# A macaron layer pair: step-0 projections among the last down tiles, six early down tiles, and the norm of the linear attention on ScalarE

**Profile.** The page is one execution under the profiler, slowest core; times in us unless marked ns, Lnnn a source line. Parts: engine busy times, 40 slices in busy tenths (PEclk is TensorE's granted clock), DMA queues, the critical chain, the costliest instruction groups (busy, mean ns, idle before and its releaser), DMA issues.

```text
span 2608.4 us, 36686 instructions; the slowest of 8 cores (2591.0 to 2608.4 us)
## 1 busy us (share of the span) xinstructions
PE 2516.6 (96%) x12384; PEld 1143.0 (44%) x12384; DVE 1631.3 (63%) x2248; ACT 633.9 (24%) x1090; POOL 74.5 (3%) x130
## 2 busy tenths in 40 slices
PE   6799999979999999999999999999999999999999
PEld 3344444434444444444444444444444444444444
DVE  5576566847776766666766666683244346666665
ACT  4212111444443111112611211251121121121120
POOL 0000000000000000000000000000000000000000
PEclk9899999989999999999999999999999999999999
DMA  8042212763336522324514322354011352432213
GB/s 204 1 73 49 41 33 41 119 91 60 65 62 86 77 39 39 41 33 57 94 18 68 49 41 33 43 92 60 17 25 33 65 87 50 67 49 41 33 25 129
DMA packets 204193, 151.92 MB, mean 58 GB/s; under 512 B 171248, under 2 KB 171376, under 8 KB 204016
## 3 DMA queue, kind: packets, MB, share of 16 engines
q0 software_dynamic: 30384, 90.19, 23.2%
q1 hardware_dynamic: 173632, 59.40, 11.5%
HBM read 189.41 MB, written 8.39 MB: 76 GB/s over the span
## 4 chain that ended last, share of the span: by engine, by line
PE 87%; DMA 3%; DVE 3%; issue 3%; ACT 2%; SPq 1%; DVEq 0%; ACTq 0%; POOLq 0%
PE P L329 39%; PE P L393 23%; PE P L462 5%; PE P L651 4%; PE P L639 4%; PE P L303 2%; PE P L312 2%; PE P L580 2%; PE P L616 2%; PE P L473 1%; DMA U<-U 1%; PE P L595 1%; DMA U<-gu_h 1%; SPq L1456 1%; DMA R<-x 1%
## 5 line engine op out<-in xcount | busy, mean ns | idle before, releaser
L393 PE MATMUL P<-U 128*128 128x512 bf16 x3072 | 676.3, 383 | 8.6 <-DVE U L1024 8.6
L329 PE MATMUL P<-XT,U 128*128 128x512 bf16 x2688 | 623.3, 380 | 9.4 <-DVE XT L951 7.2
L329 PE MATMUL P<-U 128*128 128x512 bf16 x2016 | 478.2, 380 | 1.3 <-ACT U L748 0.8
L393 PEld LDWEIGHTS P<-U 128*128 128x128 bf16 x3072 | 302.8, 99 | 377.6 <-issue 22.7
L1032 DVE SCALAR_TENSOR_TENSOR R<-P,R 128x1024 f32<-128x1024 f32 x256 | 311.4, 1217 | 249.1 <-PE P L393 249.1
L329 PEld LDWEIGHTS P<-XT,U 128*128 128x128 bf16 x2688 | 262.6, 98 | 330.2 <-issue 16.4
L329 PEld LDWEIGHTS P<-U 128*128 128x128 bf16 x2016 | 193.6, 98 | 245.2 <-issue 28.3
L744 ACT ACTIVATE SS<-P 128x512 f32<-128x512 f32 x168 | 100.3, 597 | 688.2 <-PE P L329 680.0
L1018 DVE TENSOR_TENSOR SS<-P,SS 128x1024 f32<-128x1024 f32 x168 | 204.8, 1223 | 62.9 <-PE P L329 62.9
L1010 DVE TENSOR_TENSOR U<-U,P 128x1024 bf16<-128x1024 bf16 x84 | 102.6, 1222 | 187.3 <-PE P L329 184.5
L462 PE MATMUL P<-U,XT 128*128 128x512 bf16 x768 | 181.6, 387 | 3.0 <-DVE U L1144 2.5
(11 more groups left out here) (93 smaller groups left out, 1646.1 us busy)
## 6 DMA issues: line engine op xcount, KB each, us to landing
U<-gu_h POOLq DMA_DIRECT2D x96, 512.0 KB, 7.8
U<-dn_h POOLq DMA_DIRECT2D x16, 1536.0 KB, 14.1
R<-x SPq DMA_DIRECT2D x16, 512.0 KB, 18.0
y<-R SPq DMA_DIRECT2D x16, 512.0 KB, 2.6
U<-wk_h POOLq DMA_DIRECT2D x2, 1024.0 KB, 8.7
U<-wv_h POOLq DMA_DIRECT2D x1, 2048.0 KB, 23.8
U<-wo_h POOLq DMA_DIRECT2D x1, 2048.0 KB, 18.3
U<-wv_h POOLq DMA_DIRECT2D x2, 1024.0 KB, 9.7
```

Source lines behind the costliest of these rows:

```text
L329: m = e.matmul(out, u(w0 + dc * 128, 128), mov(dc), start=start and dc == 0, stop=stop and dc == 3, skip_group_check=True)
L393: m = e.matmul(pr[:, half * 512:half * 512 + 512], u(hid(f, h, b) + (i % 4) * 128, 128), u(WD[f] + h * 1024 + half * 512, 512), start=h == ...
```

**Starting point.**

| | before |
|---|---|
| time, median of 3 | 2606.04 us (2605.65 to 2606.24) |
| the profiled execution, its own time / span of its slowest core | 2609.9 us / 2608.4 us |
| TensorE matmul busy | 2516.6 us (96%) |
| VectorE busy | 1631.3 us (63%) |
| ScalarE busy | 633.9 us (24%) |
| mean granted TensorE clock, by core | 0.989 to 0.993 |
| stage 0's first down tiles, 76.00 to 116.50 us | TensorE busy 27.80 of 40.50 us, clock 0.83 |
| last down tiles of stage 0 and step-0 projections, 480.30 to 545.78 us | TensorE busy 55.67 of 65.48 us, clock 0.96 |
| step 0 of the linear attention, 545.78 to 566.59 us | TensorE busy 17.01 of 20.81 us, clock 0.80 |

**Reference program.**

```python
# silu MLP, integer weights scaled by 1/127, hidden size 3072
def ffn(x, wg, wu, wd):
    return (silu(x @ wg.T) * (x @ wu.T)) @ wd.T
# linear attention, 16 heads of 64, phi = softplus + 1e-6, causal by a running state
#   kv += k^T v; z += k; out = (q kv) / (q z + 1e-6); then Wo
# layer 0
x = x + 0.5 * ffn0(layernorm(x))
x = x + linear_attention(layernorm(x), Wq, Wk, Wv, Wo)
x = x + 0.5 * ffn0(layernorm(x))
# layer 1
x = x + 0.5 * ffn1(layernorm(x))
x = x + softmax_attention(layernorm(x), Wq, bq, Wk, bk, Wv, bv)   # one head of 1024
x = x + 0.5 * ffn1(layernorm(x))
```

**Patch.**

- Stages 0, 2 and 3 run six down tiles of group 0 ahead of the quads, where there were eight. Stage 1 still runs none. The first quads wait for the operand sums in parts, behind their first two products.
- In stage 0 the normalising of tiles 8 to 15 on VectorE and their turns on TensorE are placed elsewhere; tile 12 is normalised beside the last unit and tiles 13 to 15 behind down tiles 0 to 2.
- The projections of step 0 (K, Q, V in two halves) stand behind down tiles 6, 7, 9, 10, 14 and 15 of group 3 of stage 0, in the two PSUM banks P6 and P7, and their softplus between the tiles' work on ScalarE and VectorE. K and Q of step 0 are turned behind 8 and 11 of the 13 norm tiles.
- In the linear attention ScalarE normalises the tiles of the next norm, behind the softplus of Q; their turns come behind those of K and Q of the next step. ScalarE also takes tiles 45 to 47.
- Sums and differences in stages 1 to 3 are formed some places earlier. In stage 3 the weight loads of chunks 1 to 3 wait for one more turn of the softmax probabilities each.

```diff
-SLAB = (((6144, 8192), (10240, 12288), (14336, 16384)),
+SLAB = (((8192, 6144), (10240, 14336), (12288, 16384)),
...
-QT, KT, QTK, KTK, V65 = 8192, 10240, 12288, 14336, 16384
+QT, KT, QTK, KTK, V65 = 8192, 9216, 10240, 11264, 12288
+LSET = 6176
...
-STEPS = [(s, 0) for s in ("k0", "k1", "q0", "q1", "v0", "v1")]
+
+STEP0 = ("k0", "k1", "q0", "q1", "v0", "v1")
+BEHIND0 = {6: "k0", 7: "k1", 9: "q0", 10: "q1", 14: "v0", 15: "v1"}
+STEPS = []
...
+    EARLY = (6, 0, 6, 6)
+
     def ffn_order(f):
 
 
         for j in range(12):
             yield (0, j // 2, j % 2) if f == 1 else (0, j % 6, j // 6)
-        if f != 1:
-            for i in range(8):
-                yield 0, i
+        for i in range(EARLY[f]):
+            yield 0, i
         for p in range(3):
             yield 0, p, 1, "q"
-        for i in range(0 if f == 1 else 8, NTL):
+        for i in range(EARLY[f], NTL):
...
-            return (None, None, 4, 5, 6, 7, None, None, None, 8, 9, 10, 11)[NUNIT[0][w]]
+            return (None, None, 4, 5, 6, 7, None, None, 8, 9, 10, 11, None)[NUNIT[0][w]]
...
-        e.wait_ge(S["v_bs"], 10 * f + (10 if g else 8))
+        if g:
+            e.wait_ge(S["v_bs"], 10 * f + 10)
         for s in range(2):
             ffn_freed(e, f, use + s)
             m2(s).then_inc(S["p_m2"], 1)
             m5(s).then_inc(S["p_m5"], 1)
             if k:
                 e.wait_ge(S["v_w2"], 2 * k - 1 + s)
+            if n == 0:
+                e.wait_ge(S["v_bs"], 10 * f + 4)
             m1(s).then_inc(S["p_m1"], 1)
+        if n == 0:
+            e.wait_ge(S["v_bs"], 10 * f + 8)
...
+                if f == 0 and w[0] == 3 and w[1] in BEHIND0:
+                    pe_proj(e, BEHIND0[w[1]], 0)
...
+        if t == 0 and kind in STEP0:
+            return 6 + STEP0.index(kind) % 2
...
-        for i, kind in enumerate(("k0", "k1", "q0", "q1", "v0", "v1")):
-            proj(kind, 0)
         for t in range(15):
             proj("k0", t + 1)
+            if t == 0:
+                e.wait_ge(S["v_res"], 63)
             scores(t, 0)
...
-            if f == 0 and NUNIT[0][w] in (1, 7, 12):
+            if f == 0 and NUNIT[0][w] in (1, 6, 11):
 
                 for i in range(4):
-                    act_rs(e, {1: 4, 7: 8, 12: 12}[NUNIT[0][w]] + i)
+                    act_rs(e, {1: 4, 6: 8, 11: 12}[NUNIT[0][w]] + i)
...
                 act_rs(e, 47)
+                act_apply(e, 47)
...
+                if f == 0 and BEHIND0.get(i + 1, "v")[0] != "v":
+                    act_ex(e, BEHIND0[i + 1], 0)
+                    act_ln(e, BEHIND0[i + 1], 0)
...
             ln("q1", t + 1)
+            if t >= 2:
+                act_apply(e, 32 + t - 2)
             if t < 14:
                 sb_copy(t)
...
+            if f == 0:
+                for k in (i - 1, i):
+                    if BEHIND0.get(k, "v")[0] != "v":
+                        (dve_fin if k < i else dve_mn)(e, BEHIND0[k], 0)
...
-            if un in (4, 5, 6, 7, 9, 10, 11, 12):
-                i = un + (4 if un < 8 else 3)
+            if 3 <= un <= 6 or 8 <= un <= 11:
+                i = un + (5 if un < 7 else 4)
                 e.wait_ge(SX[i], 16)
                 dve_stats(e, i)
-            if un in (8, 9):
-                dve_apply(e, 2 * un - 8)
-                dve_apply(e, 2 * un - 7)
-            if 6 <= un <= 8:
-                dve_sum_x(e, f, 0, un - 6)
+            if un in (7, 8, 9, 10, 12):
+                dve_apply(e, min(un + 1, 12))
+            if un in (5, 6, 7):
+                dve_sum_x(e, f, 0, un - 5)
...
         if f == 1:
-            if 7 <= un <= 9:
-                dve_sum_x(e, f, 0, un - 7)
-            elif un == 10:
-                dve_sum_x(e, f, 1, 0)
-            elif un == 11:
-                dve_sum_x(e, f, 1, 1)
-                dve_sum_x(e, f, 1, 2)
-            elif un == 12:
-                dve_diff_x(e, f, 1, 0)
-                dve_diff_x(e, f, 1, 1)
+            if 5 <= un <= 7:
+                dve_sum_x(e, f, 0, un - 5)
+            elif 8 <= un <= 10:
+                dve_sum_x(e, f, 1, un - 8)
+            elif un >= 11:
+                dve_diff_x(e, f, 1, un - 11)
...
-        if f == 0 and i < 4:
-            dve_apply(e, 12 + i)
-        j = i - 4 if f == 0 else i - 1
-        if 0 <= j < 3:
-            dve_sum_x(e, f, 1, j)
-        if f == 0 and i == 7:
+        if f == 0 and i < 3:
+            dve_apply(e, 13 + i)
+        if f == 0 and i == 4:
+            dve_sum_x(e, f, 1, 0)
+            dve_sum_x(e, f, 1, 1)
+        elif f == 0 and i == 5:
+            dve_sum_x(e, f, 1, 2)
             dve_diff_x(e, f, 1, 0)
             dve_diff_x(e, f, 1, 1)
-        elif f and i in (4, 5):
-            dve_diff_x(e, f, 1, i - 4)
-        if i in ((8, 9) if f == 0 else (6, 7)):
-            dve_diff_x(e, f, 0, i % 2)
+        elif f and i < 3:
+            dve_sum_x(e, f, 1, i)
+        elif f and i < 5:
+            dve_diff_x(e, f, 1, i - 3)
+        if i in (8, 9) if f == 0 else i in (5, 6):
+            dve_diff_x(e, f, 0, i - (8 if f == 0 else 5))
...
             mn("k0", t + 1)
-            if t >= 2:
-                dve_apply(e, 32 + t - 2)
             den(t, 0)
             fin("k0", t + 1)
...
                     e.wait_ge(S["p_q1"], 32)
+                    if h:
+                        e.wait_ge(S["d_pt"], 16 * (12 + h))
...
-        turns(16, 29)
-        for t in range(-1, 16):
+        turns(16, 24)
+        turn_k(0)
+        turns(24, 27)
+        turn_q(0)
+        turns(27, 29)
+        for t in range(16):
+            if t < 15:
+                turn_kq(t + 1)
             if t >= 2:
                 turns(32 + t - 2, 32 + t - 1)
-            if t < 15:
-                turn_kq(t + 1)
             if 0 <= t < 2:
                 turns((29, 31)[t], (31, 32)[t])
```

More of the change, by code:

```diff
@@ L180, in xn_there @@
         p, i = n // 16, n % 16
-        if p in (1, 3, 4):
-            e.wait_ge(S["a_xn"], 16 * (1, 3, 4).index(p) + i + 1)
+        if 1 <= p <= 4:
+            e.wait_ge(S["a_xn"], 16 * (p - 1) + i + 1)
         else:
-            e.wait_ge(S["v_xn"], 16 * (0, 2, 5).index(p) + i + 1)
+            e.wait_ge(S["v_xn"], 16 * (0, 5).index(p) + i + 1)
     def x_there(e, n):
@@ L430, in step_freed @@
     def step_freed(e, kind, t):
+        if t == 0 and kind in STEP0:
+            s = STEP0.index(kind)
+            if s < 2:
+                e.wait_ge(S["v_w2"], 42)
+            else:
+                e.wait_ge(S["v_sp"], s - 1)
+            return
         if kind[0] == "o" and t >= 14:
@@ L451, in step_freed, with pe_proj @@
             e.wait_ge(S["v_wo"], 2 * t3 + int(k[1]) + 1)
+    def pe_proj(e, kind, t):
+        w, sem = {"k": (WK, "w_k"), "q": (WQ, "w_q"), "v": (WV, "w_v")}[kind[0]]
+        half = int(kind[1])
+        step_freed(e, kind, t)
+        e.wait_ge(S[sem], 16 if sem == "w_v" else 32)
+        x_there(e, 16 + t)
+        for dc in range(8):
+            m = e.matmul(bank(step_bank(kind, t)),
+                         XT[:, dc * T + t * 128:dc * T + t * 128 + 128],
+                         u(w + dc * 1024 + half * 512, 512), start=dc == 0, stop=dc == 7)
+        m.then_inc(S["p_v" if kind[0] == "v" else "p_q"], 1)
     def pe_l0(e):
         def proj(kind, t):
[L456 to L465, removed]
+            pe_proj(e, kind, t)
         def wo(kind, t):
@@ L484, in scores @@
             for k, pr in enumerate(GROUPS[g]):
-                o = (t % 2) * 1024 + pr * 128
+                o = (t % 2) * LSET + pr * 128
                 for par in range(2):
@@ L508, in heads @@
                 o = k * 132
-                e.matmul(bank(6 + m3 % 2)[:, o:o + 130], u(QT + (t % 2) * 1024 + pr * 128, 128),
+                e.matmul(bank(6 + m3 % 2)[:, o:o + 130], u(QT + (t % 2) * LSET + pr * 128, 128),
                          u(SBD + pr * 130, 130), start=True, stop=False,
@@ L518, in heads @@
                     m = e.matmul(bank(3)[:, k * 129:k * 129 + 129],
-                                 u(KTK + (t % 2) * 1024 + pr * 128, 128), u(v, 129),
+                                 u(KTK + (t % 2) * LSET + pr * 128, 128), u(v, 129),
                                  start=True, stop=True)
             m.then_inc(S["p_os"], 1)
-        for i, kind in enumerate(("k0", "k1", "q0", "q1", "v0", "v1")):
-            proj(kind, 0)
         for t in range(15):
             proj("k0", t + 1)
+            if t == 0:
+                e.wait_ge(S["v_res"], 63)
             scores(t, 0)
@@ L703, in act_apply @@
         p, i, q = n // 16, n % 16, n % 8
-        k = 16 * (1, 3, 4).index(p) + i
-        f = (0, 1, 2)[(1, 3, 4).index(p)]
+        k = 16 * (p - 1) + i
+        f = (0, 0, 0, 1, 2)[p]
         e.activation(sm(C_NM + q), sm(C_MV + 2 * q), AF.Copy, scale=-1.0).then_inc(S["a_nm"], 1)
@@ L711, in act_apply @@
         e.wait_ge(S["a_nb"], k + 1)
-        if i in (2, 3):
+        if p == 2:
+            x_there(e, n - 2)
+        elif i in (2, 3):
             e.wait_ge(S["a_ss"], 21 * (f + 1))
```

(81 more changed lines are left out.)

**Forecast.** The prediction took TensorE to bound the kernel, through its idle time and the clock this costs. Its terms, 18 + 8.6 + 3.4 + 4.5 + 4 = 38.5 us, less 2 us for new waits, gave 2569 us, range 2558 to 2584 us.

**Effect.** Change in run time: -1.2%.

| | before | after |
|---|---|---|
| time, median | 2606.1 us (2605.7 to 2606.5) | 2574.6 us |
| ratio, 95% interval | | 0.9877 [0.9858, 0.9897] |
| profiled span, slowest core | 2608.4 us | 2571.7 us |
| TensorE matmul busy | 2516.6 us | 2493.9 us |
| ScalarE busy | 633.9 us | 661.6 us |

The change makes the kernel 31.5 us (1.2%) faster, and 5.6 us slower than the forecast. Executions in which one die ran at a lower clock are left out of every number here, which leaves three of the changed kernel (2573.2 to 2574.9 us).

What follows compares the result with a forecast made beforehand.

Steps and rivals of the forecast that it cites:

- The entry to the linear attention: Ahead of linear attention: 7.3 us turn wait and 20.8 us step improve, 8 us idle returns; gain 4 us net.
- first down tiles of stage 0: Stage 0 before the quads: normalising one tile ahead and sums in parts remove idle time and low clock; about 18 us.
- Down tiles kept back behind the quads: After the quads in three stages: two tiles kept back fill the 2.9 us waits for the last product; 8.6 us.
- Stage 1: In stage 1: the second wait for differences goes, giving 3.4 us.
- Loads spread out in stage 3: In stage 3: spreading the loads gives most of the 5.4 us wait for a turn, 4.5 us in the sum.
- The normalising in the steady steps of the linear attention: Steady linear attention steps: moving it off VectorE gives about 0; ScalarE's added 2 us fit its 2.2 us idle.
- the case in which the change would lose: Projection stalls 8 us, low clock, later Wo load, ScalarE 2 us in 13 steps: about 2620 us; slower 0.04.

**Why the prediction was right in sum and wrong at one step.**

The kernel was forecast at 2569 us and took 2574.6 us (before: 2606.1 us). The direction and most of the size came out; one of the five terms had the wrong sign, and others were larger than counted. That the sum still fell into its range (2558 to 2584 us) is in part luck. The entry to the linear attention came out 17.9 us worse than forecast (13.9 us lost instead of 4 us gained), which alone would have given 2587 us; clock and waits that the forecast had left out elsewhere, 4.0 us at the loads of stage 3 and 3.5 us behind the quads among them, made up for much of it.

**The main cause, first down tiles of stage 0, forecast 18 us.** TensorE turns a tile behind each of four down tiles, and the tile's normalising on VectorE stood behind the same down tile, so TensorE stood still 2.2 us four times and started the bursts between them at half the clock (granted clock 0.50 from 80 to 82 us), so that twelve matmuls took 4.44 us and not 2.75 us. This circle and the 3.85 us wait for operand differences are what the change removes there, and in the traces the stretch up to the quads saves 18.5 us. With the normalising alone put back, the kernel took 2587 us, 13 us more: this is the largest part of the gain that a run isolates. In that run's trace the stretch grows by 15.5 us, of which 8.3 us are idle time and the rest is clock. So the forecast that also priced the matmuls (4.44 against 2.6 us) came close, where the waits alone gave 12.8 us. The 2.6 us stand in no row that the forecast cites; they are what a tile takes among sixteen in a row (41.60 us). One more price was left out: behind the 3.85 us, the first twelve matmuls of the quads took 4.3 us and now take 2.6 us.

**Down tiles kept back behind the quads, forecast 8.6 us.** With eight early tiles again the kernel took 9 us more, and the three waits of 2.9 us were back. Two of them also cost 1.7 us of clock each before the change (22.57 us instead of 20.88 us for 96 matmuls in stages 2 and 3), which the forecast left out: 12.1 us and not 8.6 us by the trace.

**Stage 1, forecast 3.4 us.** From its first unit to its first quad it took 56.4 us and takes 53.0 us, since the quads' first products no longer wait for the differences: right.

**Loads spread out in stage 3, forecast 4.5 us.** The four loads issued together at 2059 us in the kernel before are now issued from 2036 to 2087 us, and the 5.4 us wait for a turn is gone. The products with V took 258.0 us from first to last and take 249.5 us: 8.5 us. This term was mis-sized: the 32 matmuls behind the wait had taken 9.66 us instead of 7.07 us, and the forecast gave that clock no price. In the kernel before:

```profile
2077.90 9.66 PE L639 MATMUL P<-U 128*128 128x512 bf16 x32 [5.43 <-DMA U<-U]
```

That the spread loads removed this wait is read from the traces alone; no run put them back together.

**The normalising in the steady steps of the linear attention, forecast 0.** A step takes 17.26 us before and 17.27 us after, with 0.6 us less on VectorE (13.5 to 12.9 us) and 1.6 us more on ScalarE (7.7 to 9.3 us). VectorE had stood waiting for TensorE's heads behind this instruction, and does so a little longer now (1.13 us instead of 0.40 us). So the forecast of 0 is right in the steady steps, though no run put the normalising back on VectorE, and ScalarE's share was 1.6 us a step and not 2 us. The forecast of 0 left out the edges: from the scores of step 1 to the first unit of stage 1 the kernel took 243.7 us and takes 245.1 us, 0.8 us of it in step 1. What the other 0.6 us are is open.

**The entry to the linear attention, forecast to gain 4 us: this step failed.** It lost 13.9 us by the traces, and with the step-0 projections alone put back the kernel took 2562 to 2564 us, 12 us less than with them moved. TensorE's waits in this stretch grew from 13.6 to 28.2 us, mostly at two places. The prediction saw the first: the moved K projection waits for the first norm turn (8 us forecast, 9.2 us measured). It did not follow the second, at the heads of step 0, where it had counted on the step getting shorter (20.8 us, against 17.3 us later). The load of Wo starts at the last down tile, as before; but before the change the turn of norm tile 28 was slow beside it while TensorE still had four projections to do (and the turns of K and Q, queued behind it, then came late by the 7.3 us that the prediction counted as gone). Now TensorE has reached step 0 by then, where ScalarE must normalise tile 30, into the buffer that turn 28 frees, before it gives the second half of K its exponential.

Turn 28 took 16.6 us beside the load, and TensorE waited 15.0 us, where it had waited 3.4 us. With the 2 MB load alone held back until that turn had landed, the wait was 6.0 us and the kernel 9.7 us faster, 2564.9 us. The prediction had named the load, but as what slows the turns of step 1, and only in the case in which the change would lose, without a price of its own: the prices given for that case (8 and 26 us, less 29.3 us of waits removed) come to about 2611 us, and nothing says how much of the 9 us up to its 2620 us is the load's.

Behind this stands a rule of the Trainium skill, "DMA: Bandwidth & Descriptors", section "Issuing engines are not separate DMA queues": transfers started by different engines run on the same 16 DMA engines and interleave. The trace agrees: a turn issued by SyncE took 16.6 us beside a load issued by GpSimd, and 4.4 us at most without it.

Of the remaining 6.0 us wait it is only argued, from ScalarE's order in that run, that it comes from the two tiles normalised between the halves of K; no run moved them, and they stood there in the kernel before too, with a wait of 3.4 us. The first wait, 9.2 us, is the turn of the first norm tile, which took 15.1 us itself, beside weight loads that GpSimd had issued 10.7 and 11.5 us ahead of it. Neither those loads nor the first K projection were moved in any run, so whether an earlier load or a later projection would remove this wait is open.

**What to carry to other kernels.**

When two engines hand a tile back and forth, look for a step that is ordered behind the very instruction that its consumer follows: one place earlier makes it free, and the gain is the idle time and the clock that it costs, here nearly as much again (8.3 us and about 7 us). When work is pulled forward across a stage's boundary, follow all that it overtakes, in every engine's queue: a bulk load that used to fall in part under other work now falls wholly on the small transfer that the next step waits for. And price each part of such a bundle by itself; here one part cost 12 us of what the others gained.

**What the runs showed of the hardware.**

- A wait of 2.9 us can cost clock: behind it, 96 matmuls took 22.57 us instead of 20.88 us in two of three stages, in the kernel before (stages 2 and 3) and again with eight early tiles (stages 0 and 2). In the third they took 20.88 us.
- Waits of 2.2 us between bursts of twelve matmuls, three times after a first of 2.3 us, went with a granted clock of 0.50 at the start of the bursts and with 4.3 to 4.4 us a burst instead of 2.75 us.
- A DMA turn of 256 KB beside a 2 MB load took 16.6 us, against 3.2 us in the median of the turns around it and at most 4.4 us with the load held back. It is an eighth of the load's size, was issued 2.4 us behind it and landed about 1 us after it (the load took 18.3 us). In the kernel before, two turns beside the same load took 17.6 and 14.8 us.
